# Batches of a sandwich layer staggered beside attention, in pieces

### Which function is being tuned?

```python
# attention, per batch (norm = layernorm without scale)
xd = norm(x) @ W_down                       # 1024 x 256, 16 heads of 16
q, k, v = xd @ toqueries, xd @ tokeys, xd @ tovalues      # per head, 16 x 16 weights
x = x + norm(softmax(q k^T * scale) v @ W_unify + b_unify)
# feed-forward, per batch
f = norm(x)
m = mix0 * f[t-1] + mix1 * f[t] + mix2 * f[t+1]
path = argmax(tanh(m @ Wo1 + bo1) @ Wo2 + bo2)
c = (m @ W1[path] + b1[path]) @ W2[path] + b2[path]       # all paths computed, masked
x = x + norm(layernorm(f + c) * gamma + beta)
```

### What does the change do?

All four batches now run in one stream of blocks. A block is 128 keys by 512 queries of four heads; batch b has 64 of them. Beside the blocks of batch b, the back of batch b-1 and the front of batch b+1 are written as pieces at fixed block numbers (`BEHIND` and `AHEAD`); on PE a piece stands behind the value products of its block, on ACT behind the two exponentials of the block, on DVE ahead of the division, which comes after every eighth block. The front of batch 0 (`FIRST`) and the back of batch 3 (`FINAL`) have no attention beside them. Scores have two double banks (0 to 3), the sums of value products banks 4 and 5, and the pieces banks 6 and 7. Key and query weights are folded into one matrix, so the keys are the down-projected features themselves; value and unify weights are folded likewise, and values are only transposed. The safety bound on the scores is checked once a batch. Loops are unrolled.

```diff
-SLOT = [u % 3 for u in range(UNITS - 4)] + [0, 1, 0, 2]
+AHEAD = {
+    0: [("xs", 0), ("xn", 0)], 2: [("T", 0, 0)], 3: [("T", 0, 1), ("xs", 1)], 4: [("D", 0, 0)],
+    5: [("D", 0, 1), ("xn", 1)], 6: [("Q", 0, 0)], 7: [("Q", 0, 1)], 8: [("V", 0, 0), ("L", 0, 0)],
+    9: [("V", 0, 1), ("L", 0, 1)], 12: [("T", 1, 0)], 13: [("T", 1, 1)], 14: [("D", 1, 0)], 15: [("D", 1, 1)],
+    16: [("Q", 1, 0)], 17: [("Q", 1, 1)], 18: [("V", 1, 0), ("L", 1, 0)], 19: [("V", 1, 1), ("L", 1, 1)],
+    20: [("B0",)], 21: [("B1",)],
+}
+BEHIND = {
+    8: [("A", 0)], 9: [("A", 1)], 10: [("A", 2)], 11: [("A", 3)],
+    12: [("ys",)], 14: [("yr",)], 16: [("rs",)], 18: [("rf",)], 19: [("f", 0)], 21: [("f", 1)],
+    22: [("F", 0, 0)], 23: [("F", 1, 0)], 24: [("F", 0, 1)], 25: [("F", 1, 1)],
+    26: [("m0",)], 27: [("mx", 1)], 28: [("mx", 2)], 31: [("H", 0)], 32: [("H", 1)], 34: [("R",)],
+    37: [("C", 0)], 38: [("C", 1)],
+    40: [("M", 0), ("I", 0)], 41: [("M", 1), ("I", 1)], 42: [("M", 2), ("I", 2)], 43: [("M", 3), ("I", 3)],
+    44: [("M", 4), ("I", 4)], 45: [("M", 5), ("I", 5)], 46: [("M", 6), ("I", 6)], 47: [("M", 7), ("I", 7)],
+    48: [("M", 8), ("I", 8)], 49: [("M", 9), ("I", 9)],
+    50: [("O", 0)], 51: [("O", 1)], 52: [("O", 2)], 53: [("O", 3)], 54: [("O", 4), ("ts", 0)], 55: [("O", 5)],
+    56: [("O", 6), ("sc", 0)], 57: [("O", 7), ("sh", 0)], 58: [("ts", 1), ("vs", 0)], 59: [("sc", 1)],
+    60: [("sh", 1), ("vh", 0), ("ln", 0)], 61: [("vs", 1)], 63: [("vh", 1), ("ln", 1)],
+}
+def stage(b, k):
+
+    pieces = [(kind, b - 1, at) for kind, *at in BEHIND.get(k, ())] if b > 0 else []
+    if b < B - 1:
+        pieces += [(kind, b + 1, at) for kind, *at in AHEAD.get(k, ())]
+    return pieces
...
         @block.scalar
...
+            def exponential(i):
+                big = i // 2
+                if big >= PROBS // 2:
+                    act.wait_ge(pv_done, big - PROBS // 2 + 1)
+                act.wait_ge(scores_done, i + 1)
+                act.activation(probs[:, i % PROBS, :], bank(2 * (i % 2), 2), ACT.Exp, scale=SCALE).then_inc(exp_done, 1)
...
+            for b in range(B):
+                if b == 1:
+                    act.wait_ge(w_ffn, 16 * W_FFN_COUNT)
+                for k in range(BLOCKS):
+                    for h in range(2):
+                        exponential(2 * (BLOCKS * b + k) + h)
+                    for kind, of, at in stage(b, k):
+                        piece(kind, of, at)
+            for kind, *at in FINAL:
+                piece(kind, B - 1, at)
...
         @block.tensor
...
+            def scores(big):
+                n, g, c, kt = block_of(big)
+                if big % (2 * RUN) == 0:
+                    pe.wait_ge(rows_loaded[g], 16 * ((ROW_LOADS + 1) * n + ROW_LOADS))
...
+                for h in range(2):
+                    i = 2 * big + h
+                    if i >= 2:
+                        pe.wait_ge(exp_done, i - 1)
+                    for j in (2 * h, 2 * h + 1):
+                        ins = pe.matmul(bank(2 * (i % 2) + j % 2), krows[g][0:ROWS, j, kt * P:(kt + 1) * P],
+                                        qrows[g][0:ROWS, j, c * CHUNK:(c + 1) * CHUNK], start=True, stop=True)
+                    ins.then_inc(scores_done, 1)
+
+            def products(big):
...
+                pe.wait_ge(exp_done, 2 * big + 2)
+                for j in range(JH):
+                    ins = pe.matmul(bank(4 + run % 2)[j * 32:(j + 1) * 32, :], vst[g][:, kt, j, :],
+                                    probs[:, (2 * big + j // 2) % PROBS, j % 2 * CHUNK:(j % 2 + 1) * CHUNK],
+                                    start=kt == 0, stop=kt == KT - 1)
+                ins.then_inc(pv_done, 1)
...
+            for b in range(B):
+                safe_or(pe, b, lambda: row_maxima(b))
+                if b == 1:
+                    pe.wait_ge(w_ffn, 16 * W_FFN_COUNT)
+                for k in range(BLOCKS):
+                    big = BLOCKS * b + k
+                    scores(big)
+                    if big:
+                        products(big - 1)
+                    for kind, of, at in stage(b, k):
+                        piece(kind, of, at)
+            products(B * BLOCKS - 1)
+            pe.wait_ge(exp_done, 2 * B * BLOCKS)
+            pe.wait_ge(acc_read, B * BLOCKS // RUN)
+            for kind, *at in FINAL:
+                piece(kind, B - 1, at)
```

More of the change, by code:

```diff
@@ L44, with bank_uses, take, block_of @@
 LAST = DM + NP
+BLOCKS = U * GROUPS * CHUNKS * KT
+RUN = KT
+PROBS = 6
+AHEAD = {
[5 rows of a table added]
+}
+BEHIND = {
[11 rows of a table added]
+}
+FIRST = [
[4 rows of a table added]
+]
+FINAL = [
[7 rows of a table added]
+]
+def stage(b, k):
[3 more added lines that the diff above has]
+    return pieces
+FILLS = ("T", "D", "Q", "V", "B1", "A", "F", "H", "R", "C", "M", "I", "O")
+def bank_uses():
+    uses, filled = {}, [0] * 8
+    def take(pieces, banks, n):
+        for kind, b, at in pieces:
+            if kind in FILLS:
+                k = banks[n % len(banks)]
+                uses[(kind, b, *at)] = (k, filled[k])
+                filled[k] += 1
+                n += 1
+        return n
+    take([(kind, 0, at) for kind, *at in FIRST], range(8), 0)
+    before = list(filled)
+    n = 0
+    for b in range(B):
+        for k in range(BLOCKS):
+            n = take(stage(b, k), (6, 7), n)
+    take([(kind, B - 1, at) for kind, *at in FINAL], (6, 7, 0, 1, 2, 3, 4, 5), 0)
+    return uses, before
+USES, FILLED_FIRST = bank_uses()
 def pair_rows(pp):
     return 2 * DM if pp < PP - 1 else LAST
+def block_of(big):
+    n, r = divmod(big, GROUPS * CHUNKS * KT)
+    g, r = divmod(r, CHUNKS * KT)
+    c, kt = divmod(r, KT)
+    return n, g, c, kt
 def build(nc, x, W_down, tokeys, toqueries, tovalues, W_unify, b_unify, mix_kernel, W1, b1, W2, b2,
@@ L119, in build, with over @@
         shift_v = sb("shift_v", [P, TILES])
[L122 to L126, removed]
+        qrows = [sb(f"qrows{g}", [P, JH, T], BF16) for g in range(GROUPS)]
+        krows = [sb(f"krows{g}", [P, JH, T], BF16) for g in range(GROUPS)]
+        vst = [sb(f"vst{g}", [P, KT, JH, 2 * S]) for g in range(GROUPS)]
+        probs = sb("probs", [P, PROBS, 2 * CHUNK])
+        turned = sb("turned", [P, 2, CHUNK])
+        joined = sb("joined", [P, CHUNKS, CHUNK])
+        rec = sb("rec", [P, CHUNK // 32])
+        def over(tile, at, shape, dt=F32):
             n = 1
@@ L155, in build @@
[L155 to L180, removed]
+        ytile = sb("ytile", [P, TILES * E])
@@ new lines, in build @@
+        xfT = sb("xfT", [P, U, T + 2])
+        shared = sb("shared", [P, 8 * T])
+        xm = over(shared, 0, [P, U, T])
+        hid = over(shared, 2 * T, [P, T])
+        hm = over(shared, 3 * T, [P, PP, T])
+        xn = over(shared, 0, [P, CT, E])
+        xnT = over(shared, T, [P, U, CHUNK])
+        rest = over(shared, 2 * T, [P, 2, CHUNK])
+        xdT = over(shared, 3 * T, [P, 2, U, CHUNK])
+        parts_b = over(shared, 5 * T, [P, 2 * PARTS, U, CHUNK], BF16)
+        wide = probs.rearrange("p k t -> p (k t)")
@@ new lines, in _, with until @@
+            first = iter(FIRST)
+            def until(stop):
+                for kind, *at in first:
+                    piece(kind, 0, at)
+                    if (kind, *at) == stop:
+                        return
+            until(("xs", 0))
+            more_constants()
+            for g in range(GROUPS):
+                pool.memset(krows[g][SPLIT:ROWS, :, :], 1.0).then_inc(ends_ready, 1)
+                pool.wait_ge(ends_ready, g + 1)
+            until(None)
+            pool.memset(xfT[:, :, 0:1], 0.0).then_inc(ends_ready, 1)
@@ L595, in features, with transposed @@
-            def features(b, h, first=False):
-                if not first:
-                    act.wait_ge(xf_kept, b)
+            act.dma_start(wu[:, :, :], W_unify.rearrange("(u p) e -> p u e", p=P)).then_inc(w_attn, 16)
+            def transposed(b, c, u):
+                wait_filled(act, "T", b, c, u)
+                if (b, c) > (0, 0):
+                    for m in range(U):
+                        before = (b, 0, m) if c else (b - 1, 1, m)
+                        wait_filled(act, "D", *before)
+                if b >= 3:
+                    wait_filled(act, "I", b - 3, CHUNKS * PP - 1)
+                empties(act.copy(xnT[:, u, :], bank_of("T", b, c, u)), "T", b, c, u)
@@ new lines, in query, with value @@
+            def query(b, c, u):
+                wait_filled(act, "Q", b, c, u)
+                act.copy(parts_of(b, c)[:, 0, u, :], bank_of("Q", b, c, u)).then_inc(h_ready, 1)
+            def value(b, c, u):
+                n = U * b + u
+                wait_filled(act, "V", b, c, u)
+                if n >= 2 * U:
+                    act.wait_ge(vst_ready, GROUPS * (n - 2 * U + 1))
+                empties(act.copy(vall[:, n % (2 * U), c * CHUNK:(c + 1) * CHUNK], bank_of("V", b, c, u)), "V", b, c, u)
@@ L625, in begin_mix @@
+            def begin_mix(b):
```

(235 more changed lines are left out.)

1315 lines of the change are left out of this document (490 added, 825 removed), and 11 rows, old and new, of tables (FINAL, FIRST).

### Where does the old version spend its time?

One profiled execution on the slowest core, in us unless ns is written; L12 is line 12 of the kernel. 1 busy time (PEld: TensorE's weight loads), 2 busy tenths in 40 slices (PEclk: granted clock), 3 DMA queues, 4 the chain that ended last, 5 costly groups with the idle time before them and its releaser, 6 DMA issues.

```text
span 927.3 us, 12710 instructions
## 1 busy us (share of the span) xinstructions
PE 823.6 (89%) x4254; PEld 306.1 (33%) x4254; DVE 339.3 (37%) x829; ACT 626.5 (68%) x751; POOL 101.3 (11%) x120
## 2 busy tenths in 40 slices
PE   4866979999999999999999999999469999989880
PEld 2433522222222222222222222223325665537260
DVE  7956930111011011101110110112573879785854
ACT  2442559999999999999999999996244335171311
POOL 5322210000000000000000000000110113121213
PEclk9988989999999999999999999999779999999995
DMA  4699440553255135415532551300000001000011
GB/s 149 179 181 194 136 137 11 60 70 45 26 69 69 25 44 69 56 26 56 69 43 26 69 69 26 43 0 1 0 0 1 1 1 38 9 23 23 0 46 46
DMA packets 43895, 49.52 MB, mean 53 GB/s; under 512 B 9317, under 2 KB 31278, under 8 KB 43862
## 3 DMA queue, kind: packets, MB, share of 16 engines
q1 hardware_dynamic: 37218, 46.89, 29.5%
q10 hardware_dynamic: 6644, 2.23, 1.2%
HBM read 31.93 MB, written 17.17 MB: 53 GB/s over the span
## 4 chain that ended last, share of the span: by engine, by line
PE 72%; DVE 13%; issue 6%; ACT 2%; SPq 2%; DMA 2%; POOL 2%; POOLq 0%; DVEq 0%; ACTq 0%
PE psum L1221 27%; PE psum L1206 27%; PE psum L1331 5%; PE psum L1306 4%; PE psum L1259 2%; DMA qk_parts<-comb 2%; PE psum L1280 2%; DVE region L949 2%; PE psum L1132 1%; ACT region L576 1%; SPq L301 1%; PE psum L1144 1%; POOL ln_v_rstd L394 1%; DVE region L1009 1%; DVE shift_v L1020 1%
## 5 line engine op out<-in xcount | busy, mean ns | idle before, releaser
L576 ACT ACTIVATE region<-psum 128x1024 f32<-128x1024 f32 x512 | 483.6, 1029 | 31.9 <-PE psum L1206 31.9
L1206 PE MATMUL psum<-region 99*128 99x512 bf16 x1024 | 269.3, 385 | 7.9 <-ACT region L576 5.5
L1221 PE MATMUL psum<-region 128*32 128x512 f32 x2048 | 272.8, 605 | 0.1
L863 DVE STREAM_TRANSPOSE region<-psum 128x512 f32<-128x512 f32 x32 | 23.0, 717 | 463.2 <-PE psum L1221 463.1
L1206 PEld LDWEIGHTS psum<-region 99*128 99x128 bf16 x1024 | 79.0, 98 | 285.4 <-ACT region L576 216.0
L1306 PE MATMUL psum<-region,w 128*128 128x512 f32 (+1 forms) x160 | 80.3, 626 | 9.7 <-DVE vall L978 9.4
L1221 PEld LDWEIGHTS psum<-region 128*32 128x32 f32 x2048 | 40.4, 108 | 109.8 <-issue 108.3
L1331 PE MATMUL psum<-w,vall 128*128 128x256 f32 (+1 forms) x320 | 71.8, 382 | 0.0
L1331 PEld LDWEIGHTS psum<-w,vall 128*128 128x128 f32 (+1 forms) x320 | 59.9, 190 | 11.3 <-issue 3.3
L646 ACT CAST region<-psum 128x512 bf16<-128x512 f32 (+1 forms) x40 | 23.0, 585 | 59.4 <-PE psum L1319 53.7
L437 POOL COPY region<-vall 128x512 f32 (+1 forms) x16 | 9.8, 617 | 445.4 <-PE psum L1221 445.4
(11 more groups left out here) (128 smaller groups left out, 606.6 us busy)
## 6 DMA issues: line engine op xcount, KB each, us to landing
region<-qk_parts SPq DMA_DIRECT2D x192, 128.0 KB
qk_parts<-comb SPq DMA_DIRECT2D x48, 256.0 KB, 3.0
xall<-in_L_attn_x SPq DMA_DIRECT2D x8, 512.0 KB, 3.4
out<-region SPq DMA_DIRECT2D x8, 512.0 KB, 2.9
w<-in_L_ffn_W ACTq DMA_DIRECT2D x2, 288.0 KB
w<-in_L_ffn_W ACTq DMA_DIRECT2D x1, 512.0 KB
shift_parts<-zeros SPq DMA_DIRECT2D x1, 384.0 KB, 2.3
region<-shift_parts SPq DMA_DIRECT2D x14, 24.0 KB
```

Of the source, the lines that this page charges most:

```text
L576: act.activation(probs[:, s % PROBS, :], bank(2 * SLOT[s], 2), ACT.Exp, scale=SCALE).then_inc(exp_done, 1)
L863: dve.transpose(den[:, c * CHUNK:(c + 1) * CHUNK], bank(6 + c)).then_inc(acc_read, 1)
L1206: ins = pe.matmul(bank(2 * SLOT[s] + c), krows[g][0:ROWS, j, kt * P:(kt + 1) * P], qrows[g][0:ROWS, j, c * CHUNK:(c + 1) * CHUNK], start=T ...
L1221: ins = pe.matmul(bank(6 + c)[j * 32:(j + 1) * 32, :], vst[g][:, kt, j, :], probs[:, (m * JH + j) % PROBS, c * CHUNK:(c + 1) * CHUNK], sta ...
```

### How long did it take before?

| what | before |
|---|---|
| median of 3 runs | 928.18 us (927.51 to 928.55) |
| profiled execution, its own time | 929.04 us |
| its span | 927.3 us |
| PE busy | 823.6 us (89%) |
| ACT busy | 626.5 us (68%) |
| DVE busy | 339.3 us (37%) |
| POOL busy | 101.3 us (11%) |
| granted PE clock, mean | 0.961 |
| chain that ended last, by engine | PE 72%, DVE 13%, issue 6% |

### What happened to the run time?

Change in run time: +7.3%.

The changed kernel takes 995.87 us (993.87 to 996.53), against 928.37 us for the kernel before on the same chip: a ratio of 1.0725, 95% interval 1.0706 to 1.0743. It is 67.5 us slower. The forecast of 940 us had the direction, with a chance of 0.57, and not the size: a loss of some 12 us was expected.

The account below looks back on a forecast made before the run. PE was taken to bound attention: front 66, attention 513, moved work 216 and back 117 us sum to 912 us, and 27 us of stalls led to a forecast of 940 us, 80% between 905 and 975 us.

Parts of the forecast that it names:

- That PE bounds attention: Attention in the kernel before: PE busy 197.94 us and ACT 189.82 us between 200 and 400 us; 2.0 us a block.
- pieces are paid there in full: Beside attention: three of four batches' other work adds 216 us to 513 us, since PE can't do both at once.
- The back of batch 3: After attention, with nothing beside it: routing, inner and outer products and last norms, about 117 us.
- Its three parts: Back of batch 3: 641 to 691 us to the routing product, about 45 us inner and outer products, 24 us norms.
- The front: Batch 0 before attention: its stores end at 54.3 us, and its row loads bring attention to about 66 us.
- The stalls beside attention: Blocks with ACT pieces, with two score slots instead of three: 9 us lost a batch, three times, 27 us.
- ACT's own time: ACT's feature, mix and last-norm pieces beside attention: about 12 us added a batch, 9 us of it counted as lost.
- in-order waits for DVE and POOL: Beside attention: waits for these engines may add to the 27 us of stalls; no size given.
- the sum: Whole kernel: 66 + 513 + 216 + 117 = 912 us without stalls; 27 us of stalls come on top.
- The loss of the third score slot: Scores in attention: two PSUM slots instead of three, so ACT can't fall behind by more than a block; no separate price.
- The other outcome that the prediction allowed for: Beside attention: the pieces let ACT catch up, nothing stalls, time is 912 us; chance of faster 0.36.

### Why the prediction had the direction and not the size

The main cause: attention was already full on PE, 507.47 us of 513.20, so the work that was moved beside it cost PE its whole time, and only idle PE could have been won. Outside attention PE idled for 97.9 us before, with four batches interleaved, and for 116.1 us after, with one front and one back that have nothing beside them. So there was no gain, and what came on top beside attention was loss: new waits, a slower clock behind them, and one score slot less. With four fifths of the outer products of three batches left out, the kernel took 951.76 us, 44.1 us less, where PE does about 42 us less: no part of them had been hidden. With three waits taken away (an early store of zeros, the last norms later, the bound on the scores read once) it took 953.80 us, 27.0 us above the kernel before: the waits, with the slower clock behind them, make some 40 of the 67.5 us of loss, and without them the change still loses.

Point by point (pieces are the parts of the neighbouring batches' work that now stand between the blocks of attention):

- That PE bounds attention, and that pieces are paid there in full, held. 216 us were forecast for the pieces, on top of 513 us of blocks; the timeline of PE gives about 211 us. The run without most of the outer products confirms the price for these: 44.1 us less, for 42 us of PE.
- The back of batch 3 was put at 117 us and took 118.0 us. Its three parts as they were stated, 50, 45 and 24 us, add up to 119; in the trace they are about 52, 44 and 23 us.
- The front was put at 66 us and took 85.3 us up to the first exponential; this term was mis-sized by 19 us. The prediction counted the stores and row loads, and left out a wait that stands in the kernel: ACT may not overwrite the zeros before they are stored, and that store is issued behind 24 row loads. It landed 16.7 us after its issue (2.3 us in the kernel before). With the store issued ahead of the loads the first exponential came at 73.9 us, and the kernel took 981.65 us, 14.2 us less. Of the other 8 us some 6 lie ahead of the first score product, which came at 71.7 us, when the row loads had landed; no row gave a time for these loads.
- The stalls beside attention were put at 27 us and took 791.5 - 513 - 216 = 62.5 us. This is the term that failed most. The prediction priced ACT's own time at the last norms and features, named in-order waits for DVE and POOL, and put nothing down for them. But at the first of the two last norms of a batch ACT stands still until DVE is done, which costs 5.1 to 5.3 us of idle PE in each of three batches, with products at a lower clock behind it. With these pieces moved the kernel took 978.02 us, 17.9 us less. ACT's own time was not priced too low by this count: with the three waits gone, the waits of PE for ACT beside attention come to 19.4 us.
- The slower clock was not in the sum. In 16 blocks of the changed kernel, most of them right behind idle PE, the score and value products take 2.5 to 3.75 us in place of 1.97. That makes about 19 us, an estimate from the timeline of PE; part of it goes when the waits go.
- The reads of the bound at the batch borders were not in the sum; PE idles 2.0 to 3.5 us at each. Taken away together with the other two waits, on PE, DVE and SP at once, they left 10.0 us more of gain than the two alone. They were not run by themselves.
- The loss of the third score slot was in the prediction only as a limit on ACT, without a price. The kernel before with two slots, and the order of products that goes with them, took 955.14 us, 27.1 us or 0.106 us a block more. By the lists of the diff 116 of the changed kernel's 256 blocks have no piece on PE, and at that price they make about 12 us, an estimate; the timeline agrees, as 96 such blocks without idle time and at full clock take 0.12 us more than 1.97 us each. Blocks with a piece hide it: with four fifths of its outer product left out, such a block took 2.49 us, 0.52 us above 1.97, and its short piece accounts for 0.54 us of that.
- The other outcome that the prediction allowed for, that nothing stalls and the time is 912 us, failed. Even with the three waits gone the kernel took 953.80 us.

What makes up the last 27 us against the kernel before is not run apart. The slots (about 12 us) and the waits of up to 1.5 us for ACT in attention, behind the features and the norms (19.4 us with the three waits gone), are in the trace and are of that size; there was no run without them.

The Trainium skill, "TensorE: Matmul & The Clock Gate", section "Architectural detail: the array is 16× 32×32, not 1× 128×128", states that ScalarE and VectorE work their queues strictly in order. This trace agrees: ACT stood for 3.75 us at a last norm, and took up the next exponential only behind it.

### What carries over to other kernels?

Before work is moved beside a stage, read which engine that stage fills: what is moved must be work of another engine, or the most that can be won is the idle time of the full engine elsewhere, less the idle time of the first fill and the last drain. Then count what each piece waits for on its own engine: here ACT, in order and with two score slots of lead, passed a wait of 3.75 us for DVE on to PE as 5.13 us. And banks that are given to the pieces are taken from the lead of the stage itself.

### What did the runs show of the hardware that was not expected?

A gap on PE can cost more than its length. After 5.13 us of idle PE, while ACT stood at a last norm, four score products took 1.94 us where four took 1.03 us elsewhere, and the granted clock over 446.3 to 450.2 us was 0.57, against 1.00 over 400 to 440 us: PE ran most of that stretch at 1.2 GHz, the lower of its two levels. The Trainium skill, "TensorE: Matmul & The Clock Gate", section "Part 1: The HAM clock gate (the "warmup" mystery)", describes these two levels and a fall to the lower one after idle time. The trace agrees for this gap.

A 384 KB store took 2.3 us to land in the kernel before and 16.7 us behind 24 queued row loads of 128 KB each, on the same issuing engine, with loads of input and weights issued right after it. Issued ahead of the row loads it landed in 3.4 us. The issuing engine was done with it in 0.43 us; only the engine that waited for its landing showed the cost.
